# Expert tiles on one core: one wide up product, and the down product taken one tile later

**Profiler page.** One profiled execution on the slowest core, in us unless ns is written; L12 is line 12 of the kernel. 1 busy time (PEld: TensorE's weight loads), 2 busy tenths in 40 slices (PEclk: granted clock), 3 DMA queues, 4 the chain that ended last, 5 costly groups with the idle time before them and its releaser, 6 DMA issues.

```text
span 7106.3 us, 112400 instructions
## 1 busy us (share of the span) xinstructions
PE 6601.5 (93%) x38900; PEld 5854.3 (82%) x38901; DVE 2197.0 (31%) x4146; ACT 2048.4 (29%) x3839; POOL 1926.7 (27%) x1907
## 2 busy tenths in 40 slices
PE   0666799988999999999999999999999999999998
PEld 0555678877888888888888888888888888888887
DVE  3777853521112221223222223132232313233121
ACT  2444432222222222223222223232232323233221
POOL 1433322255542222222222222222222222222221
PEclk9877899999999999999999999999999999999999
DMA  1222242223223332334333334343434435344222
GB/s 56 71 74 81 74 136 59 51 64 73 48 59 94 92 94 59 95 95 127 94 95 93 93 95 119 71 127 76 113 102 117 129 63 165 95 127 130 59 57 56
DMA packets 235016, 635.55 MB, mean 89 GB/s; under 512 B 45454, under 2 KB 45456, under 8 KB 234960
## 3 DMA queue, kind: packets, MB, share of 16 engines
q0 software_dynamic: 135888, 387.30, 25.4%
q1 hardware_dynamic: 99072, 247.62, 9.7%
HBM read 424.46 MB, written 210.34 MB: 89 GB/s over the span
## 4 chain that ended last, share of the span: by engine, by line
PE 78%; issue 7%; DVE 5%; POOL 5%; DMA 3%; ACT 1%; POOLq 0%; DVEq 0%; ACTq 0%
PE bank L1013 24%; PE bank L1015 24%; PE bank L1014 24%; PE bank L1008 4%; POOL slots L459 3%; DMA out_dram<-row_out,idx_s 3%; PE bank L1097 2%; DVE w_raw L646 1%; ACT w_hi L493 1%; DVE w_lo L664 1%; POOL scr L394 0%; DVE w_raw L732 0%; DVE amax L727 0%; POOL w_raw L365 0%; PE bank L1037 0%
## 5 line engine op out<-in xcount | busy, mean ns | idle before, releaser
L1013 PE MATMUL bank<-w_hi,xT_hi 128*128 128x256 f32 (+1 forms) x8528 | 2807.7, 329 | 165.1 <-DVE xT_lo L750 153.3
L1014 PE MATMUL bank<-w_lo,xT_hi 128*128 128x256 f32 (+1 forms) x8528 | 2771.6, 325 | 0.0
L1015 PE MATMUL bank<-w_hi,xT_lo 128*128 128x256 f32 (+1 forms) x8528 | 2770.2, 325 | 0.0
L1013 PEld LDWEIGHTS bank<-w_hi,xT_hi 128*128 128x128 f32 x8528 | 1634.4, 192 | 315.1 <-DVE xT_lo L750 103.9
L1014 PEld LDWEIGHTS bank<-w_lo,xT_hi 128*128 128x128 f32 x8528 | 1635.5, 192 | 139.3
L1015 PEld LDWEIGHTS bank<-w_hi,xT_lo 128*128 128x128 f32 x8528 | 1633.1, 192 | 130.4
L418 POOL DMA_INDIRECT out_dram<-row_out,idx_s x334 | 608.1, 1821 | 2356.8 <-ACT row_out L600 2257.5
L790 DVE TENSOR_TENSOR hid<-bank,silu 128x256 f32<-128x256 f32 x668 | 279.9, 419 | 2975.2 <-PE bank L1015 2975.0
L1013 PE MATMUL bank<-w_hi,hT_hi 128*128 128x512 f32 x2672 | 1077.5, 403 | 0.0
L1015 PE MATMUL bank<-w_hi,hT_lo 128*128 128x512 f32 x2672 | 1047.5, 392 | 0.0
L1014 PE MATMUL bank<-w_lo,hT_hi 128*128 128x512 f32 x2672 | 1044.8, 391 | 0.0
(11 more groups left out here) (173 smaller groups left out, 4234.3 us busy)
## 6 DMA issues: line engine op xcount, KB each, us to landing
w_raw<-in_L_ffn_w_gate_dram SPq DMA_DIRECT2D x32, 2048.0 KB, 9.2
w_raw<-in_L_ffn_w_up_dram SPq DMA_DIRECT2D x32, 2048.0 KB, 11.9
w_raw<-in_L_ffn_w_down_dram SPq DMA_DIRECT2D x32, 2048.0 KB, 13.3
tokens<-scr POOLq DMA_DIRECT2D x33, 512.0 KB, 4.8
w_raw<-in_ctx_dram SPq DMA_DIRECT2D x32, 512.0 KB, 4.7
w_raw<-in_x_dram SPq DMA_DIRECT2D x32, 512.0 KB, 3.5
out_dram<-row_out POOLq DMA_DIRECT2D x32, 512.0 KB, 3.1
idx_g<-slots POOLq DMA_DIRECT2D x337, 1.0 KB, 3.5
```

What stands on the lines that cost most here:

```text
L1013: pe.matmul(dst, xs[0], ws[0], start=first, stop=False)
L1014: pe.matmul(dst, xs[0], ws[1], start=False, stop=False)
L1015: return pe.matmul(dst, xs[1], ws[0], start=False, stop=last)
```

**Old kernel.**

| what | value |
|---|---|
| measured time, median of 3 | 7110.75 us |
| span of the profiled execution | 7106.3 us |
| TensorE matmuls, busy | 6601.5 us (93%) |
| VectorE, ScalarE, GpSimd, busy | 31%, 29%, 27% |
| TensorE idle, 900 to 2150 us | 95.5 us (1250 less 82.66, 296.45, 184.81, 400.31 and 190.48) |
| TensorE idle, 2150 to 7050 us | 0 (4900.00 busy of 4900.00) |
| granted TensorE clock, 1500 to 1950 us and 2150 to 7050 us | 0.98 and 1.00 |
| starts of two matmuls of 512 columns (gate, 3008.78 and 3009.01) | 0.23 us apart |
| starts of two matmuls of 256 columns (up, 3009.81 and 3009.93) | 0.12 us apart |
| first up matmul of the tile that begins at 3004.02 | 3009.46 us |

**Task.**

```python
x = x + xattn(layernorm(x), ctx)
n = layernorm(x)
# for each expert e, over the rows routed to it (and for the shared expert, over all rows)
gate = n @ w_gate[e]            # 1024 -> 512
up   = n @ w_up[e]              # 1024 -> 512
down = (silu(gate) * up) @ w_down[e]   # 512 -> 1024
x = x + sum over the token's experts of weight * down
```

**Modification.** The up product writes 512 columns at once to one bank, and the hidden values are multiplied, transposed and split in one piece each. In tile t TensorE takes gate(t), transposes the hidden values of tile t-1, takes up(t), transposes the rows of tile t+1, and then takes down(t-1). ScalarE and VectorE follow that order, one tile later for the hidden values, the output rows and the split of the next down weights. The weight splits get one counter for each of the three matrices. The last tile's hidden values and down product follow the loop. The diff, cut to TensorE and to ScalarE's loop:

```diff
-            def tile(it, n):
+            def rows_out(t, k, before):
+                act.wait_ge(s_down, t * 2 + 1)
+                act.wait_ge(s_idx_s[k], before + 16)
+                after(act, s_add[k], before)
+                for c in range(2):
+                    act.wait_ge(s_down, t * 2 + (c + 1))
+                    act.activation(row_out_t[k][:, c * 512:(c + 1) * 512], bank[6 + c][:], ACT.Copy,
+                                   scale=idx_s[k][:, 1:2].bitcast(F32)).then_inc(s_y, 1)
...
                 act.activation(silu[:], bank[2][:], ACT.Silu).then_inc(s_silu, 1)
+                if not first:
+                    hidden_hi(t - 1)
                 with act.If(last > 0):
                     split_hi(0, set_no * 16 + 32)
-                for u in range(2):
-                    act.wait_ge(s_hT, t * 2 + (u + 1))
-                    act.activation(hT_hi[:, 2 * u:2 * u + 2, :], v3(bank[5][:, 0:256], 2, P), ACT.Copy).then_inc(s_hhi, 1)
-                act.wait_ge(s_up, t * 2 + 2)
+                act.wait_ge(s_up, t + 1)
                 gathered_hi(t + 1)
                 with act.If(last > 0):
                     split_hi(1, set_no * 16 + 32)
...
+                if not first:
+                    if n == 0:
+                        rows_out(t - 1, 1, it * 16 - 16)
+                    else:
+                        rows_out(t - 1, 0, it * 16)
+                    with act.If(ended > 0):
+                        split_hi(2, ended_set * 16 + 32)
...
+            def hidden(t):
+                pe.wait_ge(s_h, t + 1)
+                for m in range(IB):
+                    last = pe.transpose(bank[5][:, m * P:(m + 1) * P], hid[:, m * P:(m + 1) * P], ident[:])
+                last.then_inc(s_hT, 1)
+
+            def down(t, set_no):
+                pe.wait_ge(s_hlo, t + 1)
+                pe.wait_ge(s_wlo[2], set_no * PARTS + PARTS)
+                if not (isinstance(t, int) and t == 0):
+                    pe.wait_ge(s_y, t * 2)
+                hi, lo = w_of(2, H)
+                for h in range(2):
+                    cols = slice(512 * h, 512 * h + 512)
+                    for m in range(IB):
+                        last = products(bank[6 + h][:], (hT_hi[:, m, :], hT_lo[:, m, :]),
+                                        (hi[:, m, cols], lo[:, m, cols]), m == 0, m == IB - 1)
+                    last.then_inc(s_down, 1)
...
-                for u in range(2):
-                    cols = slice(256 * u, 256 * u + 256)
-                    for k in range(KB):
-                        if u == 1 and k == KB - 2:
-                            hidden(0)
-                        last = products(bank[3 + u][:, 0:256], (xT_hi[:, k, :], xT_lo[:, k, :]),
-                                        (hi[:, k, cols], lo[:, k, cols]), k == 0, k == KB - 1)
-                    last.then_inc(s_up, 1)
+                for k in range(KB):
+                    last = products(bank[3][:], (xT_hi[:, k, :], xT_lo[:, k, :]), (hi[:, k, :], lo[:, k, :]), k == 0, k == KB - 1)
+                last.then_inc(s_up, 1)
 
                 gathered(1 - n, t + 1, it * 16 + (16 + 16 * n))
-                hidden(1)
...
+                if not first:
+                    down(t - 1, down_set)
```

More of the change, by code:

```diff
@@ L81, in xattn_moe_program @@
         tile_row = sb("tile_row", [1, 2, MT], I32)
-        pairs_i = sb("pairs_i", [P, 1], I32)
+        last_pair_i = sb("last_pair_i", [P, 1], I32)
         sel_e = sb("sel_e", [P, TT * E], BF16)
@@ L169, in xattn_moe_program @@
         s_raw = [sem(f"s_raw{c}") for c in range(3)]
-        s_whi = sem("s_whi")
-        s_wlo = sem("s_wlo")
+        s_whi = [sem(f"s_whi{c}") for c in range(3)]
+        s_wlo = [sem(f"s_wlo{c}") for c in range(3)]
         s_idx_g = [sem("s_idx_g0"), sem("s_idx_g1")]
@@ L306, in _ @@
                     else:
-                        sp.wait_ge(s_wlo, PARTS * (3 * (s - 1) + c + 1))
+                        sp.wait_ge(s_wlo[c], PARTS * s)
                     if c < 2:
@@ L313, in _ @@
                 for c, src in enumerate((w_gate, w_up, w_down)):
-                    sp.wait_ge(s_wlo, e * (3 * PARTS) + PARTS * (3 * (SH - 1) + c + 1))
+                    sp.wait_ge(s_wlo[c], e * PARTS + PARTS * SH)
                     rows = src.rearrange("e k n -> (e k) n")[bass.ds(e * src.shape[1], src.shape[1]), :]
@@ L465, in _ @@
             pool.wait_ge(s_slot_st, 16 * TOPK * TT)
-            pairs = pool.value_load(pairs_i[0:1, 0:1], min_val=SHT // 2 + 1, max_val=NT // 2)
+            last_pair = pool.value_load(last_pair_i[0:1, 0:1], min_val=SHT // 2, max_val=NT // 2 - 1)
             with pool.Fori(SHT // 2 - 2, NT // 2) as it:
-                with pool.If(it < pairs):
+                with pool.If(it < last_pair + 1):
                     for n in range(2):
@@ L471, in _ @@
             for s, more in ((s_add[0], 0), (s_add[1], 0), (s_idx_g[0], 32), (s_idx_g[1], 16), (s_idx_s[0], 16), (s_idx_s[1], 16), (s_gath[0], 16), (s_gath[1], 16)):
-                pool.wait_ge(s, pairs * 16 + more)
+                pool.wait_ge(s, last_pair * 16 + (16 + more))
                 pool.sem_inc(s_passed)
@@ L484, in split_hi @@
                     part = slice(s * CP, (s + 1) * CP)
-                    act.activation(w_hi[:, c, part], w_raw[:, c, part], ACT.Copy).then_inc(s_whi, 1)
+                    act.activation(w_hi[:, c, part], w_raw[:, c, part], ACT.Copy).then_inc(s_whi[c], 1)
             def context_hi(t, h):
@@ L570, in _, with hidden_hi, tile @@
             gathered_hi(0)
-            def tile(it, n):
+            def hidden_hi(t):
+                act.wait_ge(s_hT, t + 1)
+                after(act, s_down, t * 2)
+                act.activation(hT_hi[:], v3(bank[5][:], IB, P), ACT.Copy).then_inc(s_hhi, 1)
+            def rows_out(t, k, before):
[6 more added lines that the diff above has]
+                                   scale=idx_s[k][:, 1:2].bitcast(F32)).then_inc(s_y, 1)
+            def tile(it, n, first=False):
                 t = it * 2 + n
@@ L575, in tile @@
                 set_no = act.value_load(tile_row[0:1, 0, bass.ds(t, 1)], min_val=0, max_val=NE - 1)
+                if not first:
+                    ended = act.value_load(tile_row[0:1, 1, bass.ds(t - 1, 1)], min_val=0, max_val=1)
+                    ended_set = act.value_load(tile_row[0:1, 0, bass.ds(t - 1, 1)], min_val=0, max_val=NE - 1)
                 act.wait_ge(s_gate, t + 1)
-                act.wait_ge(s_h, t * 2)
+                if not first:
+                    act.wait_ge(s_h, t)
                 act.activation(silu[:], bank[2][:], ACT.Silu).then_inc(s_silu, 1)
+                if not first:
+                    hidden_hi(t - 1)
                 with act.If(last > 0):
                     split_hi(0, set_no * 16 + 32)
-                for u in range(2):
-                    act.wait_ge(s_hT, t * 2 + (u + 1))
-                    act.activation(hT_hi[:, 2 * u:2 * u + 2, :], v3(bank[5][:, 0:256], 2, P), ACT.Copy).then_inc(s_hhi, 1)
-                act.wait_ge(s_up, t * 2 + 2)
+                act.wait_ge(s_up, t + 1)
                 gathered_hi(t + 1)
@@ L589, in tile @@
                     split_hi(1, set_no * 16 + 32)
[L590 to L603, removed]
+                if not first:
+                    if n == 0:
[4 more added lines that the diff above has]
+                        split_hi(2, ended_set * 16 + 32)
+            tile(0, 0, first=True)
+            tile(0, 1)
+            tile(1, 0)
+            tile(1, 1)
+            with act.Fori(1, SHT // 2 - 1) as before:
                 for n in range(2):
-                    tile(it, n)
+                    tile(before + 1, n)
             act.wait_ge(s_meta, 16)
-            pairs = act.value_load(pairs_i[0:1, 0:1], min_val=SHT // 2 + 1, max_val=NT // 2)
-            with act.Fori(SHT // 2, NT // 2) as it:
-                with act.If(it < pairs):
+            last_pair = act.value_load(last_pair_i[0:1, 0:1], min_val=SHT // 2, max_val=NT // 2 - 1)
+            with act.Fori(SHT // 2 - 1, NT // 2 - 1) as before:
+                with act.If(before < last_pair):
                     for n in range(2):
-                        tile(it, n)
+                        tile(before + 1, n)
+            hidden_hi(last_pair * 2 + 1)
+            rows_out(last_pair * 2 + 1, 1, last_pair * 16)
         @block.vector
@@ L655, in split_lo @@
                     part = slice(s * CP, (s + 1) * CP)
-                    v.wait_ge(s_whi, before + (c * PARTS + s + 1))
-                    v.tensor_tensor(w_lo[:, c, part], w_raw[:, c, part], w_hi[:, c, part].bitcast(F32), ALU.subtract).then_inc(s_wlo, 1)
+                    v.wait_ge(s_whi[c], before + (s + 1))
+                    v.tensor_tensor(w_lo[:, c, part], w_raw[:, c, part], w_hi[:, c, part].bitcast(F32), ALU.subtract).then_inc(s_wlo[c], 1)
             def context_lo(t, h):
@@ L775, in gathered_lo, with hidden_lo @@
```

(87 more changed lines are left out.)

**After the run.** Run time went up by 23.4%.

The changed kernel takes 8793.17 us (median of four executions), against 7112.51 us for the kernel before: a ratio of 1.2336, with an interval of 1.2286 to 1.2385.

What follows compares the result with a forecast made beforehand. TensorE was taken as the bound, without idle time from 2150 to 7050 us. The sum was 7110 + 815 (gather waits) + 345 (32 slot-staging tiles) + 180 (weight loads) = 8450 us, range 8150 to 8800.

Steps and rivals of the forecast that it cites:

- The main cause: Routed tiles: the next gather, issued only after the scatter, lands 14.0 us after the down product, wanted within 11.4; TensorE waits.
- the clock: Matmuls behind TensorE's waits: no charge, as the granted clock was 0.98 where TensorE already idled 2 to 3 us a tile.
- Weight loads: Scatters and gathers that weight loads lengthen now show: estimated at 180 us, some 5 us per expert.
- the new round: A routed tile: 14.0 us until the gather lands plus 6.6 for transposes and down product, about 20.7 us.
- 815: Routed tiles: 2.7 us more on each of 302 tiles from waiting for the gather, 815 us.
- The gain of the wide up product: Up product: 24 wide products take 5.44 us against 5.76 for 48 narrow; 0.3 us a tile, about 110 us.

**Why the prediction was right, and where its sum was short.**

- **The main cause was foreseen.** The prediction said that GpSimd, whose order was left alone, issues the gather of the next rows only after the scatter of the previous tile; with the output rows one tile later, the gather is wanted within 11.4 us of the down product's end and lands after 14.0, so TensorE must wait. The trace of the changed kernel shows 13.8 us in a tile without a weight load, and 1425.4 us of waiting for gathers in all. With the gather put ahead of the scatter, and nothing else changed, that wait was 75.0 us and the kernel took 7034.5 us instead of 8771.99 (executions of 8727.38 to 8814.35). The late gather is thus the cause of the whole loss.
- **Where the 1706 us between the two profiled spans went.** A tile behind the stage that also writes the slot table (a routed tile, below) went from 18.00 to 22.38 us (279 tiles: 1222 us), a tile of that slot stage from 20.83 to 33.24 (32 tiles: 397), one of the first 22 from 18.89 to 22.01 between scatters (69). The sum, 1688 us, leaves 18.
- **The step that failed was the clock.** The prediction charged nothing for it, since the granted clock was 0.98 of full speed where TensorE already idled 2 to 3 us a tile. In the changed kernel, after a wait of 4.44 us the trace shows 0.59 over the matmuls from 4019.70 to 4023.10, and transposes and down product, which follow the wait and so lie on the path, took 7.48 us a routed tile instead of 6.41 at full clock: 1.07 us, 298 us over 278 tiles. In the slot stage they took 1.62 + 6.90 us, 2.1 more, 68 us over 32 tiles. Together that is 366 us, where the profiled execution, 8814.35 us, was 364 us above the predicted 8450. With 8 products that nothing reads put into each wait, the kernel took 8633.62 us, 138 less than the changed kernel: a routed tile up to its transposes, these products and the wait included, took 14.91 us against 14.90, and only the transposes and the down product behind the wait became shorter, from 7.48 to 6.89 us. The 0.98 was a mean that hid the same cost: in that stage of the kernel before, transposes and down product took 1.17 + 5.85 us against 1.01 + 5.57 later. The median of 8793.17 us is only 7 us below the upper end of the range, 8800, and the profiled execution lies above that end: with no term for the clock, it is the width of the range, and some luck, that took the time in.
- **What is known of it.** The Trainium skill, page "TensorE: Matmul & The Clock Gate", section "HAM oscillation — how this bites in real kernels", tells of a matmul kernel in which a DMA wait ahead of each group of products lets the clock fall, so that each group starts slow. The trace agrees in part: the clock is 0.59 behind the wait of 4.44 us, then 1.00, but 175 of 278 routed tiles started slow, not each.
- **Weight loads were sized about right, by luck.** The prediction allowed 180 us for scatters and gathers that weight loads lengthen, without a row behind the figure. In the 92 routed tiles with a weight load between scatter and transposes the wait was 4.73 us, in the 186 others 2.71: 2.02 us more, about 185 us in all.
- **Two figures of the working were a little high.** The parts of the new round, from the trace, are 9.66 us to the gather's issue, 4.3 to its landing and 6.56 for the rest, 20.5 us; the prediction wrote 20.7, which puts some 45 us too much into its 815. The idle time of TensorE from 900 to 2150 us before, given as 95.5 us, is 95.3 by its own terms, which changes nothing.
- **The gain of the wide up product was there, but off the path.** The prediction put it at 0.3 us a tile, 110 us. With the gather ahead of the scatter, the wide product made the kernel 85 us faster than two halves (7034.5 against 7119.12), 0.29 us a tile. In the changed kernel TensorE waits behind the up product for the gather, so a shorter one should only make the wait longer; no run put the two halves into that kernel.
- **The rest of the change, the late down product included, brought no gain.** With the gather ahead of the scatter and the up product in halves the kernel took 7119.12 us against 7111.16 before: TensorE was already full in the kernel before, 4900 of 4900 us from 2150 to 7050.

**What to carry to other kernels.**

Before work is moved one round later, follow each of its results to the engine that consumes it, and read that engine's program in order: what stands behind the wait, here the next gather behind the scatter, moves one round later too, though no line of it changes. Compare its landing with the next use, measured from the event that now releases it. If TensorE then idles in each round, charge also for the products behind the idle time at the lower clock, and read the clock over those products, not as a mean of a stage.

The Trainium skill, page "Perfetto Trace Analysis", section "DMA Optimizations", suggests that in loops one DMA-issuing engine take the inputs and another the outputs. Here both stayed on GpSimd, and putting the gather ahead of the scatter alone brought 8771.99 down to 7034.5 us; no run here moved one to another engine.

**What the runs showed of the hardware that was not expected.**

In the changed kernel a wait of 2.32 us left the clock as it was, 1.00 in this window of the transposes and the down product behind it (from 3051.55), where a wait of 4.44 us in another tile was followed by 0.59:

```profile
3051.60:3057.90 6.30, 6.30 (x32) 5.38 (x33) 1.29 (x2) 1.77 (x3) 0.00 (x0) 1.00 0.00 0
```

So the cost is uneven: 175 of 278 tiles behind the slot stage paid it, with 8.11 us for transposes and down product instead of 6.41. Behind all 71 waits of over 4 us the tile was slow, but also behind 76 of the 171 waits of 2 to 3 us; no run here shows what decides among these. And more work on TensorE, 1.8 us a tile of products that nothing reads, made the kernel 138 us faster, because it stood in a wait and left the clock at 1.00 in 207 tiles instead of 103.
